# Eight stages in one block, semaphores cleared a stage later, and a shorter start and end of some stages

**Profile.** The page is one execution under the profiler, slowest core; times in us unless marked ns, Lnnn a source line. Parts: engine busy times, 40 slices in busy tenths (PEclk is TensorE's granted clock), DMA queues, the critical chain, the costliest instruction groups (busy, mean ns, idle before and its releaser), DMA issues. The chain is left out here.

```text
span 524.2 us, 10560 instructions; the slowest of 8 cores (518.3 to 524.2 us)
## 1 busy us (share of the span) xinstructions
PE 462.9 (88%) x4098; PEld 270.6 (52%) x4098; DVE 335.9 (64%) x745; ACT 312.6 (60%) x518; POOL 301.7 (58%) x235
## 2 busy tenths in 40 slices
PE   6789999988868999999999977797978999997686
PEld 4445555447533455555554556554655455545454
DVE  4698888429768656565654667435656888871474
ACT  4777888843523545454545445336657879896453
POOL 3899589507300987797779500122648986991034
PEclk8999999977969999999999979969989999999799
DMA  7300023032010000000000000001020002320000
GB/s 140 101 1 4 2 85 99 13 83 85 1 41 0 1 0 2 1 2 0 1 1 1 2 13 1 3 5 39 1 68 0 3 1 60 93 68 25 1 1 11
DMA packets 10365, 13.88 MB, mean 26 GB/s; under 512 B 3382, under 2 KB 5569, under 8 KB 10315
## 3 DMA queue, kind: packets, MB, share of 16 engines
q1 hardware_dynamic: 10155, 12.79, 9.2%
q10 hardware_dynamic: 160, 0.41, 0.4%
HBM read 13.07 MB, written 0.13 MB: 25 GB/s over the span
## 5 line engine op out<-in xcount | busy, mean ns | idle before, releaser
L767 DVE TENSOR_REDUCE a_mx<-a_ps_m 128x1 f32<-128x512 f32 x192 | 122.7, 685 | 28.8 <-PE a_ps_m L524 27.9
L653 ACT ACTIVATE a_prob<-a_ps_s 128x1024 f32<-128x1024 f32 (+1 forms) x112 | 105.1, 959 | 24.3 <-PE a_ps_s L481 20.6
L1492 DVE TENSOR_REDUCE a_mx<-a_ps_m 128x1 f32<-128x400 f32 (+1 forms) x128 | 69.0, 572 | 42.5 <-PE a_ps_m L1335 41.3
L1423 ACT ACTIVATE a_prob<-a_ps_s 128x1024 f32<-128x1024 f32 (+1 forms) x56 | 53.5, 961 | 47.6 <-PE a_ps_s L1312 47.3
L524 PE MATMUL a_ps_m<-a_k,a_q 128*128 128x512 f16 (+1 forms) x256 | 70.4, 338 | 1.4 <-DVE a_mx L767 1.4
L1618 POOL TENSOR_TENSOR a_sum_w<-a_sum_w,a_prob 128x1024 f32<-128x1024 f32 x29 | 68.2, 2351 | 5.6 <-ACT a_prob L1423 2.3
L481 PE MATMUL a_ps_s<-a_q,a_k 128*128 128x512 f16 (+1 forms) x208 | 63.2, 381 | 1.2 <-ACT a_q L685 0.7
L501 PE MATMUL a_ps_o<-a_prob,a_v 128*9 128x128 f32 (+1 forms) x1664 | 54.5, 273 | 0.0
L501 PEld LDWEIGHTS a_ps_o<-a_prob,a_v 128*9 128x9 f32 (+1 forms) x1664 | 40.7, 90 | 16.6 <-issue 16.2
L1324 PE MATMUL a_ps_o<-a_prob,ctx_v 128*64 128x256 f32 (+1 forms) x416 | 48.7, 383 | 0.0
L1614 POOL TENSOR_TENSOR a_sum_w<-a_prob 128x1024 f32<-128x1024 f32 x8 | 18.8, 2348 | 46.3 <-ACT a_prob L1423 46.3
(11 more groups left out here) (408 smaller groups left out, 825.2 us busy)
## 6 DMA issues: line engine op xcount, KB each, us to landing
a_raw_w<-in_f_wg SPq DMA_DIRECT2D x7, 256.0 KB, 4.6
a_raw_w<-in_f_wu SPq DMA_DIRECT2D x7, 256.0 KB, 3.0
a_raw_w<-in_f_wd SPq DMA_DIRECT2D x7, 256.0 KB, 3.0
weights<-in_f_we SPq DMA_DIRECT2D x1, 512.0 KB
weights<-in_a_wq SPq DMA_DIRECT2D x1, 512.0 KB, 4.4
weights<-in_a_wk SPq DMA_DIRECT2D x1, 512.0 KB, 6.5
weights<-in_a_wv SPq DMA_DIRECT2D x1, 512.0 KB, 7.2
weights<-in_a_wo SPq DMA_DIRECT2D x1, 512.0 KB, 9.6
```

What stands on the lines that cost most here:

```text
L653: nc.scalar.activation(prob[0:n, m % PB, 0:width], op["slot"][0:n, 0:width], ACT.Exp).then_inc(ex, 1)
L767: nc.vector.reduce_max(mx[:, op["par"], op["j"], op["piece"]:op["piece"] + 1], bank[:, 0:n], AX.X).then_inc(mr, 1)
L1423: nc.scalar.activation(prob[0:n, m % PB, 0:width], ps_s[m % SB][0:n, 0:width], ACT.Exp).then_inc(ex, 1)
L1492: nc.vector.reduce_max(mx[:, op["q"], op["j"], op["piece"]:op["piece"] + 1], ps_m[(op["count"]["mm"] - 1) % MB][:, 0:n], AX.X).then_inc(mr, 1)
```

**Starting point.**

| what | value |
|---|---|
| median of 3 runs | 525.95 us (524.99 to 563.81) |
| profiled execution, its own time | 525.95 us |
| its span on the slowest core | 524.2 us (cores 518.3 to 524.2) |
| PE / DVE / ACT / POOL busy | 88% / 64% / 60% / 58% of the span |
| clearing of semaphores (L73) | 13 instructions, 44 to 330 ns, median 132 |
| last stage: logits product, sigmoid start | 491.03, 493.11 us |
| last write of x_sb; output transfer issued | 520.67 + 0.43 us; 522.02 us |
| last stage, 504 to 521.1 us: split on GpSimd (L2367) | 671 ns each |

**Computes.**

```python
x = x + xattn0(layernorm(x), ctx)   # 16 heads of 8, 1601 keys            stage a0
x = x + ffn0(layernorm(x))          # attention over heads, 8 soft experts      f0
x = x + xattn1(layernorm(x), ctx)   # 16 heads of 64                            a1
x = x + ffn1(layernorm(x))          # quantized linear, conv over tokens, silu  f1
x = x + xattn2(layernorm(x), ctx)   # 1 head of 128                             a2
x = x + ffn2(layernorm(x))          # 8 experts of 256, router, top of groups   f2
x = x + xattn3(layernorm(x), ctx)   # 16 heads of 8                             a3
x = x + ffn3(layernorm(x))          # 32 experts of 64 and a shared one         f3

# the router of ffn3 (ffn2 has a smaller one of the same kind)
scores = sigmoid(h @ gate_w.T)                 # 256 tokens x 32
combine = top8_of_4_best_groups(scores + bias) # weights of the experts
routed = einsum('tei,ehi->th', silu(g) * u * combine[:, :, None], w_down)
```

**Change tried.** All stages go into one block. Each stage has its own pool of semaphores. On entering a stage, every engine but GpSimd counts up a semaphore of its own (`inside`); GpSimd waits for all four, clears the pool of the stage before, and counts `cleared`; each engine waits for `cleared` of the stage before last. The output transfer waits for `stage_done` alone. Also:

- The identity is issued from ScalarE's queue ahead of the context. In a0 ScalarE casts the context before the key weights and loads the Exp table early; in a3 the casts of the later key weights move behind the first keys.
- In f2 and f3 the router's logits are made with tokens on the partitions, without the copy and the transposes. The last two low parts are subtracted by VectorE.
- In f0 and a2 biases come replicated from memory and are added by GpSimd or VectorE in place of products with a row of ones.
- Filler products differ in number in a0, f0, f1, f2 and f3.

```diff
@@ -59,27 +59,29 @@
     return op["count"][name] - less
 
 
-def semaphores(nc, stack):
-
-    taken = []
-
-    def clear():
+class Semaphores:
+
+
+
+
+
+    def __init__(self, nc, k):
+        self.nc, self.k, self.stack, self.taken = nc, k, ExitStack(), []
+
+    def sem(self, n):
+        handle = self.stack.enter_context(self.nc.semaphore(n))
+        self.taken.append(handle)
+        return handle
+
+    def clear(self):
         runs, first, last = {}, None, None
-        for k, handle in enumerate(sorted(taken, key=lambda h: h.num)):
+        for k, handle in enumerate(sorted(self.taken, key=lambda h: h.num)):
             first = handle.num if k == 0 or handle.num != last + 1 else first
             last = handle.num
             runs[first] = last
         for first, last in runs.items():
-            nc.gpsimd.sem_clear(range(first, last + 1))
-        nc.all_engine_barrier()
-
-    def sem(n):
-        handle = stack.enter_context(nc.semaphore(n))
-        taken.append(handle)
-        return handle
-
-    stack.callback(clear)
-    return sem
+            r = self.nc.gpsimd.sem_clear(range(first, last + 1))
+        return r
 
 
 def after_stage(engine, g, stages_done):
@@ -87,6 +89,19 @@
 
     if stages_done:
         engine.wait_ge(g.stage_done, stages_done)
+    if engine is g.nc.gpsimd and stages_done:
+
+
+        for other in g.inside:
+            engine.wait_ge(other, stages_done)
+        g.pools[stages_done - 1].clear()
+        engine.sem_inc(g.cleared, 1)
+    elif stages_done:
+        engine.sem_inc(g.inside[g.outside.index(engine)], 1)
+    if stages_done > 1:
+
+
+        engine.wait_ge(g.cleared, stages_done - 1)
 
 
 class Weights:
...
@@ -398,7 +418,6 @@
                 sp.dma_start(g.x[:, :, :], first["x"]).then_inc(x_in, 16)
                 sp.dma_start(g.cols[:, :], first["cols"]).then_inc(c_in, 16)
                 w.load_part(sp, "wk_b", "wk_b0", slice(0, 1))
-                sp.dma_start(g.ident[:, :], first["ident"]).then_inc(id_in, 16)
                 w.load_part(sp, "wq", "wq0", slice(0, 1))
                 w.load_each(sp, "bq")
                 w.load_part(sp, "wk_b", "wk_b1", slice(1, G))
...
@@ -586,11 +605,12 @@
         def _(act):
             after_stage(act, g, stages_done)
             if first:
+                act.dma_start(g.ident[:, :], first["ident"]).then_inc(id_in, 16)
                 for h, (c0, n) in enumerate(HALVES):
                     act.dma_start(stage[:, c0:c0 + n], first["ctxT"][:, c0:c0 + n]).then_inc(ctx_in[h], 16)
...
@@ -619,16 +639,18 @@
                 c0, n = HALVES[h]
                 nc.scalar.activation(ctx_b[0:DC, c0:c0 + n], stage[:, c0:c0 + n], ACT.Copy).then_inc(ctx_cast, 1)
 
-            keys_cast(slice(0, 1), "wk_b0")
             if first:
                 context_high(0)
+                nc.scalar.activation(warm[:, 1:2], g.cols[:, 0:1], ACT.Exp)
+            else:
+                nc.scalar.activation(warm[:, 1:2], g.ones[:, 0:1], ACT.Exp)
+                keys_cast(slice(0, 1), "wk_b0")
 
             act.wait_ge(turned, NT)
             nc.scalar.activation(g.xnT[:, 0, :], turn_bank[:, 0:S], ACT.Copy).then_inc(xnT_done, 1)
             if first:
+                keys_cast(slice(0, 1), "wk_b0")
                 context_high(1)
-            else:
-                keys_cast(slice(1, G), "wk_b1")
 
             act.wait_ge(bq_done, 2)
 
@@ -654,8 +676,7 @@
                 elif k == "K":
                     keys_out(op)
                 elif k == "KW":
-                    if first:
-                        keys_cast(slice(1, G), "wk_b1")
+                    keys_cast(slice(1, G), "wk_b1")
                     values_cast()
                 elif k == "V":
 
@@ -673,8 +694,6 @@
                     nc.scalar.activation(qneg[:, :], op["bank"][:, 0:S], ACT.Identity, bias=bqn[:, 0:1], scale=g.cols[:, 9:10]).then_inc(qx, 1)
                     nc.scalar.activation(qf[:, 0, :], op["bank"][:, 0:S], ACT.Identity, bias=bqs[:, 0:1], scale=g.cols[:, 1:2]).then_inc(mf, 1)
                 elif k == "QA":
-                    nc.scalar.activation(warm[:, :], g.cols[:, 0:1], ACT.Exp)
-
                     act.wait_ge(qj, 1)
                     for n in range(1, G):
                         nc.scalar.activation(qf[:, n, :], op["slot"][:, (n - 1) * S:n * S], ACT.Identity, bias=bqs[:, n:n + 1],
...
@@ -728,9 +747,12 @@
                 dve.wait_ge(wk_cast, casts)
                 nc.vector.scalar_tensor_tensor(wk_b[:, part, :], wk_c[:, part, :], g.cols[0:CB, 7:8], raw_k[:, part, :], ALU.mult, ALU.add).then_inc(wsplit, 1)
 
-            keys_rest(slice(0, 1), 1)
-            if first:
+            if not first:
+                keys_rest(slice(0, 1), 1)
+            else:
                 for h, (c0, n) in enumerate(HALVES):
+                    if h:
+                        keys_rest(slice(0, 1), 1)
 
                     dve.wait_ge(ctx_cast, h + 1)
                     nc.vector.tensor_copy(ctx_a[0:DC, c0:c0 + n], ctx_b[0:DC, c0:c0 + n])
@@ -738,8 +760,6 @@
 
                 dve.wait_ge(id_in, 16)
                 nc.vector.tensor_copy(g.ident16[:, :], g.ident[:, :]).then_inc(made, 1)
-            else:
-                keys_rest(slice(1, G), 2)
 
             def keys_split(op):
 
...
@@ -216,6 +231,11 @@
 
                 sp.wait_ge(self.low[job % self.RAW], job // self.RAW)
             sp.dma_start(self.staged(job), src[:, c, :]).then_inc(self.arrived[job % self.RAW], 16)
+
+    def finish(self, pool):
+
+        for k in range(self.RAW):
+            pool.wait_ge(self.low[k], len(self.jobs[k::self.RAW]))
 
     def by_scalar(self, job):
 
...
@@ -953,12 +973,6 @@
 
             def emit(op):
                 k = op["kind"]
-                if k == "XM":
-
-
-                    for q in range(QT):
-                        r = nc.tensor.matmul(ps_x[:, q * D:(q + 1) * D], g.ones[0:1, :], bo[:, :], start=True, stop=True)
-                    r.then_inc(bo_mm, 1)
                 if k in PAUSE or k == "M":
                     fill_pause(nc, g, ps_s[0], PAUSE.get(k, 2 if op.get("first") else 1))
                 if k == "S":
...
@@ -1128,8 +1139,9 @@
                         nc.vector.tensor_tensor(dst, dst, prob[0:n, m % PB, :], ALU.add).then_inc(sv, 1)
                 elif k == "X":
 
-                    dve.wait_ge(bo_mm, 1)
-                    nc.vector.tensor_tensor(xbo[:, :], ps_x[:, 0:S], g.xb[:, 0, :], ALU.add).then_inc(bo_added, 1)
+                    dve.wait_ge(w.arrived, w.all)
+                    nc.vector.tensor_tensor(xbo[:, :].rearrange("p (q d) -> p q d", d=D), g.x[:, :, :], bo[:, None, :].broadcast_to([P, NT, D]),
+                                            ALU.add).then_inc(bo_added, 1)
                 elif k == "C":
 
                     dve.wait_ge(sp_, op["s"] * POOLED + 2 * POOLED)
...
@@ -1701,10 +1714,9 @@
         def _(pe):
             pe.wait_ge(w.arrived, w.all)
             nc.tensor.matmul(ps_q[0][:, 0:2 * D], wdT[:, :], wup[:, :], start=True, stop=True).then_inc(folded, 1)
-            nc.tensor.matmul(ps_q[1][:, 0:C3], g.ones[0:1, :], brow[:, :], start=True, stop=False)
 
             pe.wait_ge(ready, 1)
-            nc.tensor.matmul(ps_q[1][:, D:C3], bdb[:, :], wup[:, :], start=False, stop=True).then_inc(folded, 1)
+            nc.tensor.matmul(ps_q[1][:, D:C3], bdb[:, :], wup[:, :], start=True, stop=True).then_inc(folded, 1)
 
             after_stage(pe, g, stages_done)
             for t in range(NT):
@@ -1739,11 +1751,10 @@
 
                 pe.wait_ge(o_done, t + 1)
                 nc.tensor.transpose(ps_u[t][:, 0:P], o[:, t, :], g.ident[:, :]).then_inc(o_turned, 1)
-                nc.tensor.matmul(ps_y[t][:, 0:D], g.ones[0:1, :], bo[:, :], start=True, stop=False)
-                fill_pause(nc, g, ps_t[1], 1)
+                fill_pause(nc, g, ps_t[1], 2)
 
                 pe.wait_ge(oT_done, t + 1)
-                nc.tensor.matmul(ps_y[t][:, 0:D], oT[:, t, :], wo[:, :], start=False, stop=True).then_inc(o_mm, 1)
+                nc.tensor.matmul(ps_y[t][:, 0:D], oT[:, t, :], wo[:, :], start=True, stop=True).then_inc(o_mm, 1)
                 fill_pause(nc, g, ps_t[1], 1)
 
                 pe.wait_ge(z2_done, t + 1)
...
@@ -1846,6 +1857,9 @@
             nc.gpsimd.tensor_copy(bdb[:, :], bdown[:, 0:1].broadcast_to([DC, P])).then_inc(ready, 1)
 
             after_stage(pool, g, stages_done)
+            for t in range(NT):
+                pool.wait_ge(z_done, t + 1)
+                nc.gpsimd.tensor_tensor(zb[:, t, :], z[:, t, :], bo[:, :], ALU.add).then_inc(zb_done, 1)
...
@@ -1917,7 +1931,8 @@
             def add_normed(t):
 
                 dve.wait_ge(o_mm, t + 1)
-                nc.vector.tensor_tensor(z2[:, t, :], ps_y[t][:, 0:D], z[:, t, :], ALU.add).then_inc(z2_done, 1)
+                dve.wait_ge(zb_done, t + 1)
+                nc.vector.tensor_tensor(z2[:, t, :], ps_y[t][:, 0:D], zb[:, t, :], ALU.add).then_inc(z2_done, 1)
 
             def logit(t):
 
...
```

(91 more changed lines are left out.)

8 lines of the change are left out of this document (3 added, 5 removed).

**Outcome.** New time over old: 0.9825, so faster.

The kernel after takes 515.74 us (median of 4 runs, 515.23 to 516.61); the kernel before, on the same chip, 525.93 us (median of 4). The ratio is 0.9825, with a 95% interval of 0.9804 to 0.9846, which is 9.2 us of 525.93. The plain medians lie 10.2 us apart.

A forecast was written before the change was run, and what follows sets the result against it. No engine was taken to fill the kernel; chains of short dependent steps at each stage's start and end bound it. The terms summed to 9.7 us, counted as 8.9: 517.0 us, 8 times in 10 between 512.5 and 521.5.

The forecast's parts named there:

- The boundaries between the three blocks, and the output's wait: At two block boundaries and the output transfer: about 1.2, 1.8 and 0.7 us back, less 0.4 for counters; 3.3 us.
- The expert stages: In f2 and f3: 2.4 us from the router and 1.2 us from the last two splits on VectorE.
- the router without its copy and transposes: In both expert stages: 1.2 us each, 2.4 in all; the last stage's sigmoid begins about 491.7 instead of 493.11.
- the tail with its last low parts on VectorE: At the end of both expert stages: TensorE no longer waits for GpSimd's last two splits; 0.6 us each, 1.2 in all.
- The first keys 1.5 us earlier: At the start of a0: with the identity and the context's cast moved, the first keys come 1.5 us earlier.
- 1.0 us: In a3, the last attention stage: 1.5 us of casts leave the path ahead of the first keys and queries, gaining 1.0 us.
- The bias products: In two stages, f0 and a2: the products are nearly hidden, so replacing them gives only 0.3 us.
- The allowance of 0.8 us for collisions: Whole kernel: part of an earlier start runs into transfers and GpSimd's query preparation, so 8.9 of 9.7 us count.
- the rival that the added clears and waits eat the gain (528 us): Each stage's first GpSimd or ScalarE step: clears, arrival waits and ScalarE's new order delay it some 2 us; near 528 us.

**Why the prediction came out right in total, and wrong in most of its terms.**

The forecast was 517.0 us, 8.9 us less than before, between 512.5 and 521.5, with 0.67 on a change within 2%. Measured were 515.74 us and a ratio of 0.9825, 9.2 us. The main cause is the block structure: with it alone the kernel took 5.5 us less than before (ratio 0.9896; 4.7 us by the medians). Adding f0's edits to it (biases made without products) gave 2.0 us more (0.9857), and adding the expert stages' edits instead (a shorter router, the last low parts on VectorE) gave 2.0 us as well (0.9857). The product of these three steps is 0.9896 x (0.9857/0.9896)², or 0.982, against 0.9825 for the whole change. Nothing is left for what was done to a0, a2 and a3, within the some 2.6 us that the intervals of the three ratios leave open. On the mean of the eight cores a0 took 1.7 us less and a3 1.3 us more, so that they nearly cancel.

**The boundaries between the three blocks, and the output's wait, were forecast at 3.3 us: right in place, mis-sized.** The direct part was met: with the block structure alone the seven gaps between stages went from 5.90 to 3.31 us and the output's wait from 0.92 to 0.09, 3.4 us together, each new counter and its waits costing about 0.11 us a boundary (0.32 to 0.43 us after f2). What the sum lacked is TensorE's clock. The engine stood idle for 2.51 and 2.84 us at the barriers. The 5 us that followed ran at a granted clock of 0.50, 1.2 GHz, on all cores in f3 and on six of eight in f1. With the block structure alone these heads ran at 0.66 to 1.00 in f3 and 0.56 to 0.96 in f1, where TensorE still stood idle for 1.4 us; with the added fillers of the full change and no idle time f1's ran at 1.00 on all cores. f3 lost 1.2 us more with the block structure alone (34.00 to 32.79 us) and f1 0.35. The Trainium skill, "TensorE: Matmul & The Clock Gate", Part 1, has the same two levels in its table of states, 1.2 and 2.4 GHz, and gives the lower one for an idle TensorE. The trace has that level behind both barriers (0.50 after 2.51 us idle in f3).

**The expert stages were forecast at 3.6 us, 2.4 from the router without its copy and transposes and 1.2 from the tail with its last low parts on VectorE; they gave 2.0.** The term that was mis-sized is the 1.2 us per stage for the router. The router's sigmoid came 0.76 us earlier in f2, and in f3 1.0 us earlier with the three blocks and 1.1 us earlier in one block. The full change has f3's sigmoid 2.1 us earlier (5.9 to 3.8 us after the first statistics), but the other half of that is the missing barrier's, which alone brings it to 4.8 us. The tail gave 0.4 us in f2 and 0.6 in f3, 1.0 of the 1.2 us. That is 2.9 us taken apart. In one block the two stages became 2.5 us shorter and the kernel 2.0; with the three blocks the kernel shows 1.3 us (0.9976), since f3 took 34.4 us on three cores there, whose clock was lower after the sigmoid as well.

**"The first keys 1.5 us earlier" in a0 failed.** The identity did come early: the transpose ran at 5.3 us instead of 6.8 on the median core. But ScalarE's list now has the context's cast and a table load ahead of the transposed input, and it casts the first key weights at 8.2 us instead of 6.3. The first key product came at 9.5 us in both kernels, and VectorE's first maximum of the attention scores at 14.2 us instead of 14.4. That the median core still took 1.6 us less in a0 has two sources that the prediction did not name. One lies behind the first keys: where the clock was full from 20 us on, the first to the 33rd maximum took 27.3 to 27.6 us with the change and 29.2 to 29.5 without it. The other is the clock of the first 15 us (0.77 to 0.80 before, 0.82 to 1.00 after): with the old number of fillers it was 0.77 to 0.82 on seven of eight cores, and a0 took 1.2 us more on the mean of the cores. The slowest core in a0 took 112.3 to 112.5 us in all three kernels, so the time of the kernel showed none of it (0.9827 against 0.9825).

**"1.0 us" from the casts that leave a3's path failed, with the wrong sign.** The 1.5 us of casts were read as work ahead of the first keys; in the trace before they begin at 384.90 us, behind the first key product at 384.51, and ahead only of the copy of the keys. They did leave that place, but the table load of 1.28 us that the change put ahead of the first key weights was overlooked. The first key product came 3.70 us after the stage's statistics instead of 2.18, and a3 took 0.8 us longer. With the load put back to its old place it was 2.19 us, and a3 was 0.9 us shorter than in the full change. That is 102.53 us against 102.60 before, so moving the casts brought nothing in the end: VectorE's first maximum came 0.9 us earlier, but the later keys wait for their weights, and the ninth came 0.6 us later. The load itself is what the Trainium skill, "ScalarE: Activation LUTs", on what ACT_TABLE_LOAD costs, states as about 1283 ns; the trace has the same 1.28 us.

**The bias products, forecast at 0.3 us as nearly hidden, were mis-sized most.** Without those edits f0 took from 34.1 to 37.9 us by core with the block structure alone, and up to 39.3 us in the kernel before, with a clock of 0.54 to 0.65 over 14 us of its second half on all but one of the long ones. With them all eight cores took 34.0 to 34.3 us, in every kernel that had them, and the kernel 2.0 us less (with intervals that overlap; f0's mean fell by 2.6 us). At the head of f0, at a clock of 0.50 in both, VectorE had its first queries, keys and values 4.9 us into the stage instead of 5.9 to 6.0. A product with a row of ones gave way to a filler of 128 rows at the same place. Whether the filler or the missing product keeps the clock up was not tried.

**The median of a2 rose by 0.8 us, which was not foreseen, but the slowest core gained there.** The head of a2 ran at the full clock on six of eight cores before and on none after (0.50 to 0.91 over its first 5 us). The higher median is there with the block structure alone (21.73 against 21.02 us), so it is not the edit of its bias. But two cores before, one of them the slowest of the kernel, took 24.5 us, with a clock of 0.50 for the 6 us that begin 12 us into the stage. The kernel with the three blocks and the expert edits has two such cores as well, and none of the kernels in one block has a core above 23.1 us. The mean moved by only 0.2 us. What makes the clock fall in either place was not tried.

**The allowance of 0.8 us for collisions, and the rival that the added clears and waits eat the gain (528 us),** rested on transfers, on clears and on a later first step of GpSimd or ScalarE. Of the clears nothing shows: GpSimd clears the semaphores in 10 instructions of 46 to 337 ns, and no gap between stages grew by more than 0.12 us. ScalarE's new order did delay a step, by 1.5 us in a3, which is the rival's mechanism in one stage. The total was right by luck: the boundaries and the biases were forecast at 3.6 us and gave 7.5, the expert stages and the starts of a0 and a3 were forecast at 6.1 and gave about 2, and the two errors cancel.

**What to carry to other kernels.**

A barrier costs more than its gap: read the granted clock of the microseconds behind it, and price an edit at the clock that its stretch will have, not at the one in the row. When an edit moves a table load or a cast "into idle time" on an engine, look at what stands behind it in that engine's list. Compare all cores, stage by stage, and take the mean beside the median: a gain on the median core counts only if the slowest core has it too, and a median can rise where the slowest core gains.

**What the runs showed of the hardware.**

The granted clock decides several microseconds per stage, and it differs between cores that run the same program: in a single execution of the kernel before, f0 took 34.8 us on one core and 39.3 on two others, and a2 20.9 us on four and 24.5 on two. The small edits of f0's biases and fillers settled f0 for all eight cores.

The moved table load took 1.28 us at its old and at its new place, but at the new one in a3 the first key product came 1.5 us later for it; that cost shrank to 0.9 us by the stage's end.
